# A graph network on one core: further columns of neighbour rows fetched by ScalarE's queue and by the sync engine

### What does this kernel compute?

```python
def _gcn_conv(h, W, b, src, dst, norm, n_nodes):      # four of these in a row
    h = h @ W
    msg = h[src] * norm[:, None]                      # 100000 edges, 6250 nodes, 128 or 256 wide
    return jax.ops.segment_sum(msg, dst, num_segments=n_nodes) + b

# and, between the convolutions and an attention layer, the mean over neighbours
neigh_sum = jax.ops.segment_sum(user_states[edge_dst], edge_src, num_segments=n)
counts = jax.ops.segment_sum(jnp.ones(...), edge_src, num_segments=n)
neigh_mean = neigh_sum / jnp.maximum(counts, 1.0)[:, None]
```

### What was edited?

ScalarE issues row fetches from its own queue, one or two rows with each column it walks over, for columns 170, 306, 442, 578 and 714 of the first three convolutions, 102, 170, ... 714 of the last (10) and 90, 192, ... 702 of the mean (7). The rows of one column go to one new tile, and the first row of the next is held until TensorE has multiplied the one before. In the mean the sync engine fetches columns 120, 256, 392, 528 and 664, in units of eight rows spread over 136 columns. GpSimd leaves all these columns out. The lists of row numbers are written ahead: those of the convolutions with three DMAs instead of one while the messages are made, those of the mean in the last convolution through DRAM. Three small memsets set the column of ones in the fetched tiles before the mean. The diff is cut to its core.

```diff
-FETCHED = tuple(range(FETCH_FIRST, SUMMED, FETCH_STEP))
+FETCHED = range(FETCH_FIRST, SUMMED, FETCH_STEP)
+ALSO_SORTED, ALSO_LAST = range(170, SUMMED, 136), range(102, SUMMED, 68)
+MEAN_FETCHED, MEAN_ALSO = range(120, SUMMED, 136), range(90, SUMMED, 102)
+DST_LISTS, SRC_LISTS = (FETCHED, ALSO_SORTED, ALSO_LAST), (MEAN_FETCHED, MEAN_ALSO)
 FETCH_EACH = 8
+ALSO_BEHIND = 2
...
-    fetched = FETCHED if k == "dst" else ()
-    units = [(FETCH_STEP * x + u * FETCH_STEP // (P // FETCH_EACH), x, u) for x in range(len(fetched))
+    fetched, also = (FETCHED, ALSO_SORTED if per else ALSO_LAST) if k == "dst" else (MEAN_FETCHED, MEAN_ALSO)
+    units = [(of - fetched.step + u * fetched.step // (P // FETCH_EACH), x, u) for x, of in enumerate(fetched)
              for u in range(P // FETCH_EACH)]
+    but = tuple(fetched) + tuple(also)
+    also_each = next(n for n in (1, 2, 4, 8) if n * (also.step - 2 * ALSO_BEHIND) >= P)
...
         def _(act):
                     if layer:
                         layer.act(act, q * G8 + j)
+                    fetch_also(q * G8 + j)
+
+            def fetch_also(t):
+                for x, of in enumerate(also):
+                    row = (t - (max(of - also.step, 0) + ALSO_BEHIND)) * also_each
+                    if 0 <= row < P:
+                        if row == 0 and x:
+                            act.wait_ge(c.mm.sem, c.mm.n + item(also[x - 1]) + 1)
+                        if row % FETCH_EACH == 0:
+                            also_at.load(row, first_row(also) + x)
+                        for e in range(row, row + also_each):
+                            act.dma_start(s.also_rows[e:e + 1, 0:width], table[also_at(e), 0:width]
+                                          ).then_inc(s.also_fetched[x % 2].sem, 16)
...
-            gather(c, pool, k, table, to, ready, half_group, 2 * RING, but=fetched)
+            gather(c, pool, k, table, to, ready, half_group, 2 * RING, but=but)
...
         def _(pe):
+                    if t in also:
+                        of_rows, x = s.also_rows[:, 0:used], also.index(t)
+                        pe.wait_ge(s.also_fetched[x % 2].sem, s.also_fetched[x % 2].n + 16 * P * (x // 2 + 1))
...
+class RowsAt:
+
+    def load(self, row, x):
+        _, self.vals = self.c.nc.values_load_multi_w_load_instructions(
+            self.s.fetch_index[x:x + 1, row:row + FETCH_EACH], engines=[mybir.EngineType.Activation], min_val=0,
+            max_val=NB * P - 1, skip_runtime_bounds_check_because="rows of nodes, as the gathers take them")
+
+    def __call__(self, row):
+        return bass.ds(self.vals[row % FETCH_EACH], 1)
```

More of the change, by code:

```diff
@@ L906, with first_row @@
 FETCH_FIRST, FETCH_STEP = 68, 68
-FETCHED = tuple(range(FETCH_FIRST, SUMMED, FETCH_STEP))
-FETCH_EACH = 8
+FETCHED = range(FETCH_FIRST, SUMMED, FETCH_STEP)
+ALSO_SORTED, ALSO_LAST = range(170, SUMMED, 136), range(102, SUMMED, 68)
+MEAN_FETCHED, MEAN_ALSO = range(120, SUMMED, 136), range(90, SUMMED, 102)
+DST_LISTS, SRC_LISTS = (FETCHED, ALSO_SORTED, ALSO_LAST), (MEAN_FETCHED, MEAN_ALSO)
+SRC_ROW = sum(len(x) for x in DST_LISTS)
+FETCH_EACH = 8
+ALSO_BEHIND = 2
+assert not any(set(x) & set(y) for x, y in ((FETCHED, ALSO_SORTED), (FETCHED, ALSO_LAST)) + tuple([SRC_LISTS] if SRC_LISTS else []))
+def first_row(of):
+    lists = DST_LISTS + SRC_LISTS
+    at_ = next(i for i, x in enumerate(lists) if x is of)
+    return sum(len(x) for x in lists[:at_])
 assert FETCH_FIRST >= STASH * (G8 // 2) and NT + 1 < FETCH_FIRST
@@ L1087, in load @@
                 if q == RING + 1:
[L1088 to L1091, removed]
+                    for of in DST_LISTS:
+                        columns = s.dst_rows.rearrange("(t p) w -> t p w", p=P)[of[0]:of[-1] + 1:of.step]
+                        row = first_row(of)
+                        sp.dma_start(s.fetch_rows[0][row:row + len(of), 0:P].unsqueeze(2), columns[:, :, SRC:SRC + 1],
+                                     allow_slow_non_contiguous=True).then_inc(s.fetch_listed.sem, 16)
                     lefts(0)
@@ L1251, in _ @@
             written_out(NG, reduce, RING)
-            dve.wait_ge(s.fetch_listed.sem, s.fetch_listed.n + 16)
-            nc.vector.tensor_copy(s.fetch_index[0:len(FETCHED), :], s.fetch_rows[0][0:len(FETCHED), 0:P])
+            dve.wait_ge(s.fetch_listed.sem, s.fetch_listed.n + 16 * len(DST_LISTS))
+            nc.vector.tensor_copy(s.fetch_index[0:SRC_ROW, :], s.fetch_rows[0][0:SRC_ROW, 0:P])
             for t in range(NCH, NCH + layer.after):
@@ L1913, in aggregate @@
     joins = before is join_src
-    fetched = FETCHED if k == "dst" else ()
-    fetched_rows = lambda t: s.fetch_rows[FETCHED.index(t) % 2][:, 0:used]
-    units = [(FETCH_STEP * x + u * FETCH_STEP // (P // FETCH_EACH), x, u) for x in range(len(fetched))
+    fetched, also = (FETCHED, ALSO_SORTED if per else ALSO_LAST) if k == "dst" else (MEAN_FETCHED, MEAN_ALSO)
+    fetched_rows = lambda t: s.fetch_rows[fetched.index(t) % 2][:, 0:used]
+    units = [(of - fetched.step + u * fetched.step // (P // FETCH_EACH), x, u) for x, of in enumerate(fetched)
              for u in range(P // FETCH_EACH)]
+    but = tuple(fetched) + tuple(also)
+    also_each = next(n for n in (1, 2, 4, 8) if n * (also.step - 2 * ALSO_BEHIND) >= P)
+    assert FETCH_EACH % also_each == 0
     with nc.Block() as block:
@@ L1940, in body @@
                         layer.act(act, q * G8 + j)
+                    fetch_also(q * G8 + j)
[10 more added lines that the diff above has]
+                                          ).then_inc(s.also_fetched[x % 2].sem, 16)
+            also_at = RowsAt(c, s)
             lay_places(c, nc.scalar)
+            if k == "src":
+                act.wait_ge(s.src_sent.sem, s.src_sent.n + 48)
             if per or layer:
@@ L2032, in product @@
                         landed, h = c.gathered[2 * r + j // half_group], 2 * q + j // half_group
-                        pe.wait_ge(landed.sem, landed.n + landed_by(h, half_group, 2 * RING, but=fetched))
+                        pe.wait_ge(landed.sem, landed.n + landed_by(h, half_group, 2 * RING, but=but))
                     t = q * G8 + j
@@ L2039, in product @@
                     if t in fetched:
-                        of_rows, x = fetched_rows(t), FETCHED.index(t)
+                        of_rows, x = fetched_rows(t), fetched.index(t)
                         pe.wait_ge(s.fetched[x % 2].sem, s.fetched[x % 2].n + 16 * P * (x // 2 + 1))
+                    if t in also:
+                        of_rows, x = s.also_rows[:, 0:used], also.index(t)
+                        pe.wait_ge(s.also_fetched[x % 2].sem, s.also_fetched[x % 2].n + 16 * P * (x // 2 + 1))
                     if t < TC:
@@ L2071, in fetch_until @@
                     if x >= 2 and u == 0:
-                        sp.wait_ge(c.mm.sem, c.mm.n + item(FETCHED[x - 2]) + 1)
-                    fetch_rows(c, s, sp, table, fetched_rows(FETCHED[x])[:, 0:width], x, u)
+                        sp.wait_ge(c.mm.sem, c.mm.n + item(fetched[x - 2]) + 1)
+                    fetch_rows(c, s, sp, table, fetched_rows(fetched[x])[:, 0:width], x, u, first_row(fetched) + x)
             for h in range(STASH):
@@ L2084, in _ @@
                 of_src = Begin(c, "src", mybir.EngineType.SP)
+                for of in SRC_LISTS:
+                    row = first_row(of) - SRC_ROW
+                    sp.dma_start(s.src_columns[:, row:row + len(of)], c.idx["src"][:, of[0]:of[-1] + 1:of.step].bitcast(F32),
+                                 allow_slow_non_contiguous=True).then_inc(s.src_sent.sem, 16)
             if slots:
@@ L2094, in _ @@
                         sp.dma_start(c.left_lo["src"][:, b, :], s.left_places[of_src(b), :]).then_inc(m.sent.sem, 16)
+                        if b == 1:
+                            sp.wait_ge(s.src_sent.sem, s.src_sent.n + 32)
+                            rows = sum(len(of) for of in SRC_LISTS)
+                            sp.dma_start(s.fetch_index[SRC_ROW:SRC_ROW + rows, :].bitcast(F32).unsqueeze(2),
+                                         s.src_columns.rearrange("p t -> t p").unsqueeze(2),
+                                         allow_slow_non_contiguous=True).then_inc(s.src_sent.sem, 16)
                 if b >= late:
@@ L2101, in _ @@
                 sp.wait_ge(m.sent.sem, m.sent.n + 16 * (NT + 1))
+                sp.wait_ge(s.src_sent.sem, s.src_sent.n + 48)
             layer.stored(sp)
-    end_pass(c, 2 * RING, half_group, but=fetched)
+    end_pass(c, 2 * RING, half_group, but=but)
     end_left(c)
@@ L2107, in aggregate @@
         s.fetched[x % 2].n += 16 * P
+    for x in range(len(also)):
+        s.also_fetched[x % 2].n += 16 * P
     if joins:
@@ L2118, in aggregate, with fetch_rows @@
         m.evicted.n += last_
-def fetch_rows(c, s, sp, table, to, x, u):
+def fetch_rows(c, s, sp, table, to, x, u, at_):
     _, vals = c.nc.values_load_multi_w_load_instructions(
```

(15 more changed lines are left out.)

### What does the profiler show before the change?

The page is one execution under the profiler, slowest core; times in us unless marked ns, Lnnn a source line. Parts: engine busy times, 40 slices in busy tenths (PEclk is TensorE's granted clock), DMA queues, the critical chain, the costliest instruction groups (busy, mean ns, idle before and its releaser), DMA issues. The chain is left out here.

```text
span 8147.0 us, 123284 instructions
## 1 busy us (share of the span) xinstructions
PE 5564.4 (68%) x23182; PEld 3817.3 (47%) x23182; DVE 5728.0 (70%) x15020; ACT 3362.8 (41%) x10639; POOL 5997.5 (74%) x6371
## 2 busy tenths in 40 slices
PE   7779746766666666677667676666665555788885
PEld 4445423333444444444444444344444444577774
DVE  7998768888666666767666676555544444699997
ACT  3334357777455552434334333000001111477775
POOL 5777767777677777777677776777777777777775
PEclk9999988888888888999899998788865656788887
DMA  2112144444222225444444444544433332222221
GB/s 86 59 60 71 60 134 118 122 119 117 73 65 65 64 61 149 121 120 121 119 141 121 120 121 132 125 119 118 118 98 62 62 62 60 53 55 55 55 55 43
DMA packets 642646, 748.95 MB, mean 92 GB/s; under 512 B 263264, under 2 KB 502004, under 8 KB 641748
## 3 DMA queue, kind: packets, MB, share of 16 engines
q0 software_dynamic: 237328, 566.29, 25.9%
q1 hardware_dynamic: 404275, 174.62, 8.7%
q10 hardware_dynamic: 272, 0.14, 0.0%
HBM read 615.75 MB, written 124.77 MB: 91 GB/s over the span
## 5 line engine op out<-in xcount | busy, mean ns | idle before, releaser
L968 DVE TENSOR_TENSOR acc<-acc,ps 128x256 f32 (+3 forms) x4662 | 1744.0, 374 | 1484.4 <-PE ps L2043 1177.6
L1315 POOL DMA_INDIRECT rows<-table_gcn,index_dst x1944 | 1853.3, 953 | 659.8 <-issue 567.8
L2043 PE MATMUL ps<-rows,hot 128*128 128x256 f32 (+2 forms) x5452 | 1475.7, 404 | 1118.7 <-DMA rows<-table_gcn,index_dst 375.7
L2043 PEld LDWEIGHTS ps<-rows,hot 128*128 128x128 f32 x5452 | 1073.0, 242 | 1507.4 <-issue 639.2
L1930 ACT ACTIVATE ut<-u,fld 128x128 f16<-128x128 f16 x1568 | 541.9, 392 | 1513.9 <-DVE u L1978 1500.8
L1315 POOL DMA_INDIRECT rows<-table_gat,index_dst x830 | 784.0, 945 | 267.8 <-issue 243.8
L1315 POOL DMA_INDIRECT rows<-table_mean,index_src x782 | 739.5, 946 | 249.2 <-issue 233.5
L1315 POOL DMA_INDIRECT rows<-table_lin,index_dst x782 | 738.0, 944 | 247.3 <-issue 235.3
L1269 PE MATMUL ps<-prod,hot 128*128 128x257 f32 x1564 | 592.8, 494 | 351.0 <-DVE acc L968 186.7
L2022 PE MATMUL ps<-prod,ut 128*128 128x392 f16 x3136 | 731.9, 361 | 0.2 <-ACT ut L1930 0.2
L1315 POOL DMA_INDIRECT hot_v<-table_gcn,index_dst x570 | 543.6, 954 | 173.7 <-issue 160.9
(11 more groups left out here) (455 smaller groups left out, 10967.3 us busy)
## 6 DMA issues: line engine op xcount, KB each, us to landing
fld<-dst_rows SPq DMA_DIRECT2D x98, 544.0 KB, 4.3
fetch_rows<-table_gcn SPq DMA_DIRECT2D x2304, 1.0 KB
rows<-table_gcn,index_dst POOLq DMA_INDIRECT x1944
prod<-table_gcn SPq DMA_DIRECT2D x1920, 1.0 KB
table_gcn<-acc SPq DMA_DIRECT2D x147, 128.0 KB
fld<-left_rows SPq DMA_DIRECT2D x147, 128.0 KB
pay<-dst_rows SPq DMA_DIRECT2D x832, 1.0 KB
rows<-table_gat,index_dst POOLq DMA_INDIRECT x830
```

What stands on the lines that cost most here:

```text
L968: c.nc.vector.tensor_tensor(to, to, product, ALU.add).then_inc(c.added.sem, 1)
L1315: pool.indirect_dma_start(to(q, j), None, table, bass.IndirectOffsetOnAxis(ap=c.idx[k][:, t:t + 1], axis=0)).then_inc(c.gathered[q % per]. ...
L2043: product_ = pe.matmul(c.ps[:, bank(q, j), 0:used], c.hot[:, r % 2, j, :], of_rows, start=t <= SUMMED, stop=t < SUMMED or t == TC - 1)
```

### How long did it take before?

| what | before |
| --- | --- |
| median of 3 runs | 8143.02 us (8142.01 to 8146.09) |
| the profiled execution's time | 8148.85 us |
| its span | 8147.0 us |
| GpSimd busy | 5997.5 us (74%), 6371 instructions |
| VectorE busy | 5728.0 us (70%) |
| TensorE busy (matmul) | 5564.4 us (68%) |
| ScalarE busy | 3362.8 us (41%) |

### What was expected?

GpSimd's unbroken gathers were taken to bound the convolutions and the mean: 37 columns x 1.25 = 46 us, less 6 us of allowances, leaves 40 off 8143. Predicted 8103 us, 8 times in 10 between 8094 and 8135 us.

### Faster or slower?

Change in run time: +1.8%.

The kernel after takes 8284.41 us (8282.87 to 8290.45, 3 runs) against 8143.02 us: a ratio of 1.0175, with an interval of 1.0152 to 1.0198. It is 141 us slower.

The account below looks back on a forecast made before the run.

Parts of the forecast that it names:

- 46 us of gathers: Convolutions and mean: 37 columns taken off GpSimd's gathers at 1.25 us each save 46 us.
- 6 us of costs: Allowances: 2 us for TensorE waiting on late last rows, 4 us for the sync engine's overload in the mean.
- GpSimd's gathers set the pace: Convolutions and mean: gathers run without a break, one column per 1.25 to 1.26 us; each column fetched elsewhere saves one.
- ScalarE's queue can carry the rows: At 0.49 us a row, issuing adds 39% to 49% busy in the first convolution, 78% to 9% in the last.
- The sync engine's overload in the mean would be 41 us in 750: Mean: 566 fetched rows want 277 us against 236 us of waits, 41 us too much while slot loads run.
- all of the 41 us unabsorbed: Strongest opposing case: the mean grows by 41 us where it should shrink by 15; 8153 us, no faster.
- Most of the overload would be absorbed: Mean: left-row lead (19 us) and TensorE's room behind gathers (35 us) absorb most, made good after slot loads; 4 us allowed.
- The last convolution would gain 12.5 us: Last convolution: 10 columns taken off GpSimd's gathers, at 1.25 us each.

### Why was the prediction wrong?

**The main cause.** A kernel 40 us faster was forecast (46 us of gathers less 6 us of costs), and it became 141 us slower. In the mean the sync engine was given five columns to fetch row by row while it was loading slots, and its queue could not keep the pace of the gathers. A bin cost it 23.8 us where the gathers ask for 18.7. TensorE then waited for the left rows (141.5 us) and at each fetched column (up to 43.4 us), GpSimd's ring of gathered rows filled, and the mean grew from 992.7 to 1141.5 us. With those five columns given back to GpSimd alone the mean took 983.8 us and the kernel 8138.38 us, beside 8157.24 for the kernel before on the same chip, a second one. With ScalarE's seven taken away instead the mean stayed at 1140.0 us.

**GpSimd's gathers set the pace, 1.25 us for each column taken off.** Right in direction, and too high in the convolutions. ScalarE's seven columns in the mean gave 8.9 us for an expected 8.8. The first three convolutions gave 4.4, 5.2 and 3.2 us for 6.25 each, two thirds of what was forecast; what took the rest was not looked for.

**ScalarE's queue can carry the rows.** Right in the main. New waits of TensorE for ScalarE appeared in the layer's work (72.5 us in the last convolution of the kernel without fetches and lists in the mean), but with ten columns taken off that stage was 10.2 us shorter than before, of 12.5 forecast. The Trainium skill, page "DMA: Bandwidth & Descriptors", section "Issuing engines are not separate DMA queues", says that starting DMAs from several engines only saves the sequencer's time to initiate them, "which is usually small relative to the DMA itself". Here that time, summed over many short DMAs, decided. A row of 512 bytes takes 7.70 / 16 = 0.48 us of the issuing queue. The same kind of fetch cost nothing measurable in the mean on ScalarE's queue and 149 us on the sync engine's, while the DMA engines were busy for 28% of the stretch from 6104 to 6905 us.

**The sync engine's overload in the mean would be 41 us in 750.** This step failed, and it is the main one. The prediction named the right queue, but took its free time from a window of 750 us (236 us of waits) that ran on past the end of the slot loads. The slot loads end at 6713 us, the window at 6900, and 166 of the 236 us lie in that last quarter. Inside the slot loads it had 70.1 us free in 610. In those 610 us there are 489 gathers, and the 128 rows of a fetched column are spread over 136 columns, so 489 / 136 x 128 = 460 fetched rows, which at 0.49 us want 225 us. The overload is thus 225 - 70 = 155 us in 610, where 41 in 750 was forecast. Over the 35 bins with slot loads, 655 us at the gathers' pace, that makes some 166 us. In the trace the slot loads ended 889 us after the mean's first gather (6892 - 6003), where before it was 701 (6713 - 6012): the queue came 188 us late. Part of the rest may be the load of the first eight row numbers into registers, which the 0.49 us leaves out: in one bin of the kernel after 0.76 us between the end of the slot loads (6279.18 + 15.15) and the row fetches behind them (6295.09). Even with all of the 41 us unabsorbed, the prediction would have come to 8153 us, 131 too low.

**Most of the overload would be absorbed.** The allowance was 19 us of lead of the left rows and 35 us of gathered rows, 54 in all. It is a fixed stock, used up once, and it would have swallowed 41 us. Against 188 us it would leave 134. The mean cost 149 us where a gain of 15 was expected, 164 in all, so about 24 us was absorbed and not 54. The program offers a reason: the last rows of a fetched column are issued one to two turns later than the left rows that TensorE needs at the same time, so TensorE stops at the fetched column first. How many us that adds was not isolated. With the same slot loads spread over 46 bins instead of 35, the mean fell to 1040.3 us, which shows that the load of a bin decides most of it.

**The last convolution would gain 12.5 us.** It lost 5.0. The prediction did not price the writing of the mean's row lists, a term that it put at nothing. It holds up the sync engine's queue by 18 to 19 us just as the rows of column 68 are due: from the writing of the left rows' places to the next row fetches 50.5 us pass, and 32.9 in the kernel before. Without the lists the stage took 965.8 us instead of 981.0. The two list DMAs fill the queue for 18.29 us and their landing is waited for 13.3 us, but this is not their cost alone. They stand behind the DMA of the places, which the kernel before has too, and there the load of left rows behind it takes 12.56 us of the queue instead of 0.36. The same page of the Trainium skill, section "Rules for kernel authors", says that a strided last dimension is lowered to one descriptor for each element. The trace agrees in kind: the places and the two lists are 6656, 640 and 896 numbers of 4 bytes (26.0, 2.5 and 3.5 KB), 8192 in all, and from 5091 to 5142 us the trace has 9579 packets of under 512 bytes.

### What carries over to other kernels?

Before work is moved to a queue that looks idle, take its free time only from the stretch in which its other work runs, and compare the sum per turn of the loop with the pace of that loop. A ring or a lead absorbs a delay once, but not an overload that comes back with each turn. A side queue that loads what the main engines need is on the critical path once it has fallen behind by more than its lead.

### What did the runs show of the hardware?

A fetch of one row with its number in a register occupied the issuing queue for 0.46 to 0.49 us, with the register work between two of them, and the size of the row made no difference: a row of 1 KB took 11.76 / 24 us, a row of 512 bytes 7.34 / 16 to 7.70 / 16 us. A slot load of 1 KB in 8-byte pieces took 13.54 / 24 = 0.56 us in one bin and 15.15 / 24 = 0.63 in another. A left-row load of 64.5 KB took 0.36 us.

The DMA of many 4-byte pieces was cheap to issue, and the next one on the queue was not. The 6656 numbers of the places took 0.50 us of the queue, and the DMA behind them 11.26 to 12.56 us if it was a load of left rows, which elsewhere takes 0.36 us. With the two lists behind them, these took 18.29 us together and the load of left rows still 12.43 us.
